# A three-layer interaction tower: who takes the relu of the second block, and in how many steps VectorE adds and folds

### Which function is being tuned?

```python
e = jnp.stack([tbl_0[ids[:, 0]], ..., tbl_31[ids[:, 31]]], axis=1)   # 1024 x 32 x 16, f32
x0 = xk = e
for W in (W0, W1, W2):                        # 32 x 32 x 64, then 32 x 64 x 64 twice
    xk = relu(einsum('bmd,bhd,mhk->bkd', x0, xk, W))
    outs.append(jnp.sum(xk, axis=2))          # sum over the 16 values of d
z = jnp.concatenate(outs, axis=1)             # 1024 x 192
h = jnp.concatenate([z, dense_ctx], axis=1)   # 1024 x 208
h = jnp.maximum(h @ W_top1 + b_top1, 0.0)
h = jnp.maximum(h @ W_top2 + b_top2, 0.0)
y = h @ W_top3
```

### Which lines change?

ScalarE takes the relu of block 1 too (`set_other_relu`, straight into `zacc`). VectorE adds the two blocks from SBUF: layer 0 in one instruction of 512 elements, layers 1 and 2 together in one of 1,024, during the next tile. One fold of all three layers (768 and 384 elements) in the next tile's block 0 replaces a fold of layer 0 in block 1 and one of layers 1 and 2 in block 0. Only the last tile keeps the addition out of PSUM for layers 1 and 2. On TensorE the third multilayer step moves from after the seventh pair of layer 2 to after the fifth, right behind the transposes, and ScalarE's copy of its result goes ahead of the copy of the transposes.

```diff
         z_pool = sb("z_pool", [P, ZP_SLOTS, 2, N])
         z_extra = sb("z_extra", [P, NE])
         xs = [sb(f"xs{l}", [P, N]) for l in (1, 2)]
-        zrelu = [sb(f"zrelu{l}", [P, NH]) for l in range(3)]
+        zrelu_all = sb("zrelu", [P, 3, NH])
         zacc_all = sb("zacc", [P, 3, NH])
         zacc = [zacc_all[:, l, :] for l in range(3)]
         zsum = [sb("zsum01", [2 * K, P]), sb("zsum2_dense", [K + DENSE, P])]
@@ -556,59 +556,62 @@
                     dve.wait_ge(rot_in[i], 32 * (2 * t + k))
                     product(z_before[0, blk(t, k), i], t, in0, x0_rot[:, 2 * i:2 * i + 2, :])
 
-            def add_relu(l, t):
-
+            def add_first(t):
+
+                dve.wait_ge(zacc_set[0], 2 * t + 2)
+                nc.vector.tensor_tensor(zacc[0], zacc[0], zrelu_all[:, 0, :], ALU.add).then_inc(zacc_added[0], 1)
+
+            def add_other_two(t):
+
+                for l in (1, 2):
+                    dve.wait_ge(zacc_set[l], 2 * t + 2)
+                nc.vector.tensor_tensor(zacc_all[:, 1:3, :], zacc_all[:, 1:3, :], zrelu_all[:, 1:3, :],
+                                        ALU.add).then_inc(zacc_added[1], 1)
+
+            def fold_sums(t):
+
+                for l in (0, 1):
+                    dve.wait_ge(zacc_added[l], t + 1)
+                for n, width in enumerate((NH // 2, NH // 4)):
+                    if n == 1:
+                        dve.wait_ge(zacc_folded, 2 * t + 1)
+                    nc.vector.tensor_tensor(zacc_all[:, :, 0:width], zacc_all[:, :, 0:width],
+                                            zacc_all[:, :, width:2 * width], ALU.add).then_inc(zacc_folded, 1)
+
+            def add_last(l):
+
+                t = TILES - 1
                 dve.wait_ge(*acc_done(l, t, 1))
-                dve.wait_ge(zacc_set[l], t + 1)
-                if l == 0:
-                    dve.wait_ge(xs_x1_ready, 2 * t + 1)
-                    dve.wait_ge(x1_ready[NAT], 2 * t + 2)
-                    dve.wait_ge(x1_ready[SWP], 2 * t + 2)
-                    if not (isinstance(t, int) and t == 0):
-                        dve.wait_ge(z_summed, t)
+                dve.wait_ge(zacc_set[l], 2 * t + 1)
+                dve.wait_ge(z_summed, t)
                 if l == 1:
                     dve.wait_ge(xs_x2_ready, 2 * t + 2)
                     dve.wait_ge(x2_ready[NAT], 2 * (2 * t + 2))
                     dve.wait_ge(x2_ready[SWP], 2 * (2 * t + 2))
-                nc.vector.scalar_tensor_tensor(zacc[l], acc[l][:, :], 0.0, zrelu[l][:, :], ALU.max,
+                nc.vector.scalar_tensor_tensor(zacc[l], acc[l][:, :], 0.0, zrelu_all[:, l, :], ALU.max,
                                                ALU.add).then_inc(zacc_added[l], 1)
-
-            def fold_sums(t, l0, l1):
-
-                for l in range(l0, l1):
-                    dve.wait_ge(zacc_added[l], t + 1)
-                for n, width in enumerate((NH // 2, NH // 4)):
-                    if n == 1:
-                        dve.wait_ge(zacc_folded, 4 * t + (1 if l0 == 0 else 3))
-                    nc.vector.tensor_tensor(zacc_all[:, l0:l1, 0:width], zacc_all[:, l0:l1, 0:width],
-                                            zacc_all[:, l0:l1, width:2 * width], ALU.add).then_inc(zacc_folded, 1)
 
             def body(t):
                 first_tile = isinstance(t, int) and t == 0
                 for k in range(2):
                     for i, (v, j) in enumerate(l1_dve(blk(t, k))):
                         cin_pair(1, t, k, v, j, l1_phases(blk(t, k)).index(v))
-                        if k == 0 and i == 1 and first_tile is False:
-                            dve.wait_ge(z_used, l2_phase_end(blk(t, -1), SWP) + since(t, PER_TILE))
-                            dve.wait_ge(zacc_set[2], t)
-                            nc.vector.scalar_tensor_tensor(zacc[2], acc[2][:, :], 0.0, zrelu[2][:, :], ALU.max,
-                                                           ALU.add).then_inc(zacc_added[2], 1)
+                        if k == 0 and i == 2 and not first_tile:
+                            add_other_two(t - 1)
                         if k == 1 and i == 4:
-                            add_relu(0, t)
+                            add_first(t)
                     if not is_last(t, k):
                         dve.wait_ge(rep_ready, 2 * t + k + 1)
                         layer0(t, k + 1, bank(k, 2)[:, :])
                     if k == 0 and not first_tile:
-                        fold_sums(t - 1, 1, 3)
-                    if k == 1 and not (isinstance(t, int) and t == TILES - 1):
-                        fold_sums(t, 0, 1)
+                        fold_sums(t - 1)
                     for i, (v, j) in enumerate(l2_dve(blk(t, k))):
                         if j == 0:
                             first_pair_of_x2(t, k, v)
                         else:
                             cin_pair(2, t, k, v, j, 3 + v)
-                        if k == 1 and i == 4:
-                            add_relu(1, t)
+                        if is_last(t, k) and i == 4:
+                            add_last(1)
 
             def split_ids():
 
@@ -707,7 +710,7 @@
                 body(t)
             body(TILES - 2)
             body(TILES - 1)
-            add_relu(2, TILES - 1)
+            add_last(2)
 
         @block.scalar
         def _(act):
@@ -781,10 +784,19 @@
                                          x0_rep[:, NH * side:NH * side + NH])
                 ins.then_inc(rep_ready, 1)
 
-            def set_relu(l, t, k):
-
-                act.wait_ge(*acc_done(l, t, k))
-                nc.scalar.activation(zrelu[l][:, :], acc[l][:, :], ACT.Relu).then_inc(zacc_set[l], 1)
+            def set_relu(l, t):
+
+                act.wait_ge(*acc_done(l, t, 0))
+                if not (isinstance(t, int) and t == 0):
+                    act.wait_ge(zacc_added[min(l, 1)], t)
+                nc.scalar.activation(zrelu_all[:, l, :], acc[l][:, :], ACT.Relu).then_inc(zacc_set[l], 1)
+
+            def set_other_relu(l, t):
+
+                act.wait_ge(*acc_done(l, t, 1))
+                if not (isinstance(t, int) and t == 0):
+                    act.wait_ge(z_summed, t)
+                nc.scalar.activation(zacc[l], acc[l][:, :], ACT.Relu).then_inc(zacc_set[l], 1)
 
             def write_x0t(t, g0, g1, written):
                 for rep_ in range(2):
@@ -885,17 +897,21 @@
                     if not last:
                         x1_swp(t, k + 1)
                         if k == 0:
-                            set_relu(1, t, 0)
+                            set_relu(1, t)
                         if k == 1:
-                            set_relu(0, t, 2)
+                            set_other_relu(1, t)
+                            set_relu(0, t + 1)
+                    if k == 1 and not first_tile:
+                        y_out(t - 1)
                     if k == 1 and more:
                         move_half(t + 2, 0)
-                    if k == 1 and not first_tile:
-                        y_out(t - 1)
                     if not last:
                         x1_nat(t, k + 1)
+                    if k == 1 and not last:
+                        set_other_relu(2, t)
                     if k == 0:
-                        set_relu(2, t, 0)
+                        set_relu(2, t)
+                        set_other_relu(0, t)
                         if not first_tile:
                             h1_out(t - 1)
                     if not last_tile:
@@ -932,7 +948,7 @@
                            wt2_in.rearrange("p c (f j) -> p c j f", j=JC2)).then_inc(mlp_ordered, 1)
             x1_nat(0, 0)
             x1_swp(0, 0)
-            set_relu(0, 0, 0)
+            set_relu(0, 0)
             rep(0, 1)
             body(0)
             with act.Fori(1, TILES - 2) as t:
@@ -957,10 +973,7 @@
                     pe.wait_ge(xs_x2_ready, 2 * t + k)
                     pe.wait_ge(x2_ready[NAT], 2 * (2 * t + k))
                     pe.wait_ge(x2_ready[SWP], 2 * (2 * t + k))
-                if k == 1:
-                    pe.wait_ge(zacc_set[l], t + 1)
-                else:
-                    pe.wait_ge(zacc_added[l], t + k // 2)
+                pe.wait_ge(zacc_set[l], 2 * t + k)
 
             def pair(l, z, weights, start, stop):
                 for c in range(2):
@@ -1057,7 +1070,7 @@
                                         ident[:, :]).then_inc(emb_transposed, 1)
 
             def sum_d(t):
-                pe.wait_ge(zacc_folded, 4 * (t + 1))
+                pe.wait_ge(zacc_folded, 2 * (t + 1))
                 for l in range(3):
                     ins = nc.tensor.matmul(psm[K * (l % 2):K * (l % 2) + K, P * (l // 2):P * (l // 2) + P], sel[:, :],
                                            zacc[l][:, 0:P], start=True, stop=True)
@@ -1102,7 +1115,7 @@
                 pe.wait_ge(z01_copied, 1)
                 for jc in range(JC1):
```

(12 more changed lines are left out.)

### Where does the old version spend its time?

One profiled execution on the slowest core, in us unless ns is written; L12 is line 12 of the kernel. 1 busy time (PEld: TensorE's weight loads), 2 busy tenths in 40 slices (PEclk: granted clock), 3 DMA queues, 4 the chain that ended last, 5 costly groups with the idle time before them and its releaser, 6 DMA issues.

```text
span 629.6 us, 8924 instructions
## 1 busy us (share of the span) xinstructions
PE 594.7 (94%) x3046; PEld 242.7 (39%) x3046; DVE 585.9 (93%) x398; ACT 355.6 (56%) x665; POOL 443.4 (70%) x305
## 2 busy tenths in 40 slices
PE   4498999999999999999999999999999999999988
PEld 3352332234443353334443353334443354334434
DVE  4759999999999989999999999999999999999873
ACT  0163754729384673829475573829485574829361
POOL 5767887888888884887878887988878460806220
PEclk9589999999999999999999999999999999999999
DMA  6899989994999789695997879795997779690000
GB/s 169 191 237 266 214 242 213 269 211 112 218 203 273 154 239 215 205 216 129 253 253 188 167 221 214 229 221 129 242 267 188 155 241 217 214 215 18 2 0 1
DMA packets 60175, 119.82 MB, mean 190 GB/s; under 512 B 15271, under 2 KB 33734, under 8 KB 60054
## 3 DMA queue, kind: packets, MB, share of 16 engines
q1 hardware_dynamic: 49414, 114.69, 73.9%
q0 software_dynamic: 7584, 1.96, 3.6%
q10 hardware_dynamic: 3152, 2.86, 1.7%
HBM read 115.27 MB, written 5.25 MB: 191 GB/s over the span
## 4 chain that ended last, share of the span: by engine, by line
PE 53%; POOL 21%; DVE 10%; issue 7%; DMA 5%; SPq 2%; ACT 2%; ACTq 0%; DVEq 0%; POOLq 0%
PE acc L968 46%; POOL emb L447 12%; DVE z_dve L529 8%; POOL z_pool L472 8%; DMA x0b<-x0t 2%; PE psm L1071 2%; SPq L426 2%; PE psm L1079 2%; DMA x_rot<-in_tbl_dram 2%; DMA x0t<-emb_t 1%; DVE z_dve L549 1%; PE acc L983 1%; ACT xq L771 1%; PE psm L1086 1%; ACT xs L717 0%
## 5 line engine op out<-in xcount | busy, mean ns | idle before, releaser
L529 DVE TENSOR_TENSOR z_dve<-xq,x0b 128x2048 f32<-128x2048 f32 x179 | 398.6, 2279 | 13.0 <-ACT xq L717 7.5
L968 PE MATMUL acc<-z_dve,w_cin 128*64 128x512 f32 x1688 | 387.2, 596 | 10.7 <-DVE z_dve L529 7.9
L472 POOL TENSOR_TENSOR z_pool<-x0b,xs 128x2048 f32<-128x2048 f32 x45 | 205.2, 4564 | 88.8 <-ACT xs L717 88.3
L447 POOL DMA_INDIRECT emb<-in_tbl_dram,ids_all x224 | 218.6, 976 | 67.2 <-issue 61.3
L968 PEld LDWEIGHTS acc<-z_dve,w_cin 128*64 128x64 f32 x1688 | 127.3, 136 | 231.3 <-issue 166.3
L754 ACT ACTIVATE xq<-acc 64x512 f32<-64x512 f32 x64 | 36.5, 570 | 123.1 <-PE acc L968 122.3
L968 PE MATMUL acc<-z_pool,w_cin 128*64 128x512 f32 x360 | 85.0, 593 | 1.4 <-POOL z_pool L472 1.3
L549 DVE TENSOR_TENSOR z_dve<-xq,x0b 128x1024 f32<-128x1024 f32 x64 | 75.7, 1215 | 7.0 <-ACT xq L754 5.0
L717 ACT ACTIVATE xs<-acc 64x512 f32<-64x512 f32 x124 | 73.4, 592 | 1.7
L771 ACT ACTIVATE xq<-acc 32x512 f32<-32x512 f32 x128 | 72.2, 564 | 1.9
L725 ACT ACTIVATE xq<-acc 32x512 f32<-32x512 f32 x128 | 72.2, 564 | 1.7
(11 more groups left out here) (99 smaller groups left out, 241.1 us busy)
## 6 DMA issues: line engine op xcount, KB each, us to landing
x0b<-x0t SPq DMA_DIRECT2D x120, 512.0 KB, 16.7
x_rot<-x0t SPq DMA_DIRECT2D x60, 512.0 KB
x_rep<-x0t SPq DMA_DIRECT2D x15, 512.0 KB
x0b<-x0t SPq DMA_DIRECT2D x16, 256.0 KB, 8.0
emb<-in_tbl_dram,ids_all POOLq DMA_INDIRECT x224
x0t<-emb_t SPq DMA_DIRECT2D x28, 128.0 KB
w_cin<-in_L_rec_W_dram SPq DMA_DIRECT2D x16, 64.0 KB, 3.3
x_lo<-x0t SPq DMA_DIRECT2D x15, 64.0 KB, 9.7
```

Source lines behind the costliest of these rows:

```text
L447: nc.gpsimd.indirect_dma_start(out=rows[:, D * f:D * f + D], out_offset=None, in_=tables[f], in_offset=bass.IndirectOffsetOnAxis(ap=ids_al ...
L472: nc.gpsimd.tensor_tensor(z_pool[:, n % ZP_SLOTS, :, :], x0b[b % 2][:, 2 * j:2 * j + 2, :], xs[l - 1][:, :].unsqueeze(1).broadcast_to([P, ...
L529: nc.vector.tensor_tensor(z_dve[:, base % Z_SLOTS, :, :], in0.unsqueeze(1).broadcast_to([P, 2, N]), in1, ALU.mult).then_inc(z_made, 1)
L968: ins = nc.tensor.matmul(acc[l][K * side:K * side + K, :], weights[c], z[:, c, NH * side:NH * side + NH], start=start and c == 0, stop=sto ...
```

### How long did it take before?

| | |
|---|---|
| median of 3 runs | 632.36 us (631.37 to 632.46) |
| the profiled execution | 631.51 us, span 629.6 us |
| TensorE busy | 594.7 us, 94% |
| VectorE busy | 585.9 us, 93% |
| GpSimd busy | 443.4 us, 70% |
| ScalarE busy | 355.6 us, 56% |
| granted TensorE clock, mean | 0.984 |

### Did it help?

Slower: a run takes 0.69% more time than it did.

The changed kernel takes 635.8 us (median of 10 runs, 634.95 to 638.49) where the kernel before takes 631.91 us in the same series: a ratio of 1.0069, 95% interval 1.0055 to 1.0082. (The ratios in this document compare means, so they can differ by a tenth of a per cent from the ratio of the medians; each run is compared with the kernel before in its own series.) It is slower by 3.9 us, about three and a half times the 1.1 us of the sum, and outside the range. The profiled execution took 634.42 us with a span of 632.6 us, so its span is 3.0 us longer than that of before; it is the fastest execution of the changed kernel, 1.4 us under the median.

What follows compares the result with a forecast made beforehand. VectorE was taken to bound a stretch of about 34 us in each tile; plus 0.28 us a tile, 1.7 us over six, less some 0.5 us in the first tile, gave about plus 1.1 us: 633.4 us, range 630.2 to 635.2.

Steps and rivals of the forecast that it cites:

- the sum: Whole kernel: plus 0.28 us a tile over six repetitions, plus 1.7 us, less some 0.5 us: about plus 1.1 us.
- layer 0's addition: VectorE's addition of layer 0's two blocks: the prediction has no term for it, only layer 0's fold of about 0.7 us.
- The bound: Each tile, 327.23 to 361.59 us: VectorE has no gap for about 34 us, then TensorE waits 0.26 us for its product.
- A saving ahead of the wait: VectorE before 327 us in a tile: what it saves, layer 0's fold of about 0.7 us, is eaten waiting for ScalarE.
- the way to the other side: VectorE's load falls about 0.4 us a tile; if its wait for ScalarE moves along, about 629.9 us; faster 0.28.
- The sizes in the stretch: VectorE's gapless 34 us: double addition 1.13 us, wide fold 1.40 us; old 2.25, new 2.53, plus 0.28 us a tile.
- The first tile: VectorE never waited there; an addition and layer 0's fold go before the later wider steps: some 0.5 us net gain.
- ScalarE's relus and the moved multilayer step: Three more relus of about 0.6 us fall into ScalarE's idle time; the earlier multilayer step is the same TensorE work.

### Why was the prediction wrong?

The prediction was 633.4 us, 1.1 us over the kernel before; the measured loss is 3.9 us. The main cause of the measured outcome: the change makes VectorE's addition of layer 0 an instruction with both inputs in SBUF, in the place where GpSimd's multiplication of the same block is under way. In four of eight tiles it then takes 2.2 to 2.4 us instead of 0.68, and the tile 0.9 to 1.0 us longer instead of 0.3 to 0.4. With the addition moved behind the layer-0 products the kernel took 633.0 us (ratio 1.0023 to the kernel before), with it left in place but reading PSUM 632.86 us (1.0022), where the whole change took 635.8 (1.0069); put alone into the kernel before, this addition gave 635.52 us (1.0069).

- The step that failed: layer 0's addition. The prediction looked ahead of VectorE's wait for ScalarE only for what the change saves (layer 0's fold of about 0.7 us, which was said to be eaten by that wait) and never costed layer 0's addition anew. That term was silently left at the old 0.6 us, though one input of the addition moved from PSUM to SBUF. It grew by up to 1.7 us; with the fold of 0.66 us gone, VectorE came to the wait 1.0 us later, the wait of 0.28 us was used up, and about 0.7 us went through. With the 0.33 us of the stretch below that is about the 1.0 us by which the tile at 311 us got longer.
- The bound. The prediction took each tile to have a stretch, from VectorE's wait for ScalarE to TensorE's wait for VectorE 34 us later, in which VectorE's work counts one for one. Right: with the addition moved a tile took 71.08 us, and with layer 0's fold also taken out of that stretch again 70.69 us; the kernel went from 633.0 to 631.35 us.
- A saving ahead of the wait is worth nothing. Right as well: with the additions short, VectorE waited 4.9 us for ScalarE's copies where it had waited 1.7, and the tile was no shorter than before. So the way to the other side, a kernel of 629.9 us, did not come.
- The sizes in the stretch. The double addition was put at 1.13 us and the wide fold at 1.40 us to the next start. Measured 1.13 and 1.45, so the stretch grew by 0.33 us where 0.28 was forecast. In the two later tiles without a collision the whole tile is 0.29 and 0.36 us longer; with the addition moved it is 0.30 to 0.44 us longer, and the last 0.1 us of that is not explained.
- The first tile. Forecast some 0.5 us shorter. Measured from VectorE's second product of the tile to the first wide fold: 139.16 - 48.53 = 90.63 us against 140.24 - 48.88 = 91.36 us, 0.73 us shorter.
- ScalarE's relus and the moved multilayer step. Forecast to cost nothing. Right: with the multilayer step back in its old place the changed kernel took 636.83 us, no less; and with two of the three relus, or with all three and the addition moved, it took the same 633 us.
- The sum. 0.33 us in each of six tiles is 2.0 us, the four collisions add about 0.6 us each, 2.4 us; the first tile gives 1.1 us back (0.35 us of that is an earlier start of the products, not of the change) and the end 0.3 us: 3.0 us, the difference of the two profiled spans. The medians differ by 3.9 us; the remaining 0.9 us are not traced to a place. The prediction's own terms, 1.7 less 0.5, give 1.2 us where it wrote 1.1. That the kernel would be slower was forecast for a reason that held; but more than half of what the six tiles lost came from the collisions, which the sum did not have. Without them the kernel took 633.0 us, close to the 633.4 forecast.

The collision can be read off two timelines: the addition started at 311.77 us, GpSimd's multiplication ended at 313.57, the addition at 314.14. These times fit an addition that did nothing until GpSimd was through and then ran its own half microsecond. The Trainium skill, "SBUF — State Buffer", section "Who interferes with whom", says that a VectorE instruction with two SBUF inputs contends with a GpSimd instruction that reads SBUF, while one with at most one SBUF input outside the two-port modes doesn't. The runs here agree on both halves: 2.2 to 2.46 us with two SBUF inputs, 0.68 us with one of them in PSUM, beside the same multiplication. Looked up while costing the diff, that sentence would have pointed at this addition; the trace before could not price it, as it has no VectorE instruction with two SBUF inputs under a GpSimd multiplication (its folds lie beside GpSimd's gathers and keep their 0.29 to 0.68 us).

### What carries over to other kernels?

When work is handed to another engine, cost again each instruction that stays, by where its operands now lie: an addition out of PSUM became one out of SBUF, and its length then depended on what GpSimd did at that moment. Ahead of an engine's wait, a saving is lost, but a cost is absorbed only up to the length of the wait (0.28 us here); ask for both how large they are against it. And a step put into a stretch where the engine never waits is paid in full in every tile, even if the engine's total goes down.

### What did the runs show of the hardware?

- An addition of 512 elements with both inputs in SBUF, started inside GpSimd's multiplication of 2,048 elements, ended 0.55 to 0.57 us after that multiplication had, in all twelve cases: four in the changed kernel, four with the multilayer step back in its old place, four with this addition alone put into the kernel before. It took 2.20 to 2.46 us. The extra time is inside its recorded duration, so the engine counts as busy; VectorE's busy time went up by 4.5 us, and no wait shows it.
- GpSimd's small product right behind, begun while the addition was still to run, took 0.91 to 0.95 us in these twelve cases instead of about 0.46.
- GpSimd's multiplication kept its 4.55 to 4.58 us when it had started first. The one case of the opposite order, in the kernel with the addition moved and the folds split, lengthened it to 4.95 us and left VectorE's double addition, also with both inputs in SBUF, at 1.22 us:

```profile
128.67 1.22 DVE L568 TENSOR_TENSOR zacc<-zacc,zrelu 128x1024 f32<-128x1024 f32 x1
...
129.37 4.95 POOL L472 TENSOR_TENSOR z_pool<-x0b,xs 128x2048 f32<-128x2048 f32 x1
```

- A gather of GpSimd begun inside the wide fold of the changed kernel took longer too, here 1.65 us instead of 0.94 or 0.95; no tile is known to have lost time by it:

```profile
139.16 1.54 DVE L578 TENSOR_TENSOR zacc<-zacc 128x768 f32<-128x768 f32 x2
...
139.28 1.65 POOL L447 DMA_INDIRECT emb<-in_tbl_dram,ids_all  x1 [0.30 <-issue]
```

- TensorE's clock had no part: its mean granted share was 0.984 before and 0.989 after, and 1.00 in every stretch of both between 100 and 600 us.
